# LayerNorm stage of a fused attention and FFN kernel: squares to ScalarE, normalising to VectorE, four transpose banks

## The edit

- GpSimd does no squares any more. ScalarE squares the whole tile in one activation and its accumulator gives the sum of squares.
- VectorE no longer sums squares. It forms the negative mean, and after the exponential it normalises the tile itself, as (x + (-mean)) * rstd, to bf16.
- ScalarE's order is: square of tile t, eight evacuations of tile t-1, logarithm and exponential of tile t.
- The transposes have four PSUM banks, two for even and two for odd tiles.
- Tile 0's x comes as two half-width DMAs, one issued by SyncE, one by ScalarE.

```diff
-        sq2 = [p1ctx.enter_context(nc.sbuf_tensor(f"sqscr{i}", [P, 2048], F32))
+        sqd = [p1ctx.enter_context(nc.sbuf_tensor(f"sqd{i}", [P, 4096], BF16))
                for i in range(2)]
-        tr_ps = [... nc.psum_tensor(f"tr_ps{i}", [P, 512], BF16)) for i in range(2)]
+        tr_ps = [... nc.psum_tensor(f"tr_ps{i}", [P, 512], BF16)) for i in range(4)]
...
 sync:
                     if tt >= 3:
-                        sy.wait_ge(SCA.h, p1_norm_mark[tt - 3])
-                        sy.wait_ge(PL.h, 2 * (tt - 3) + 2)
-                    sy.dma_start(out=xt[tt % 3][:], in_=x_in[tt * P:(tt + 1) * P, :])
+                        sy.wait_ge(VEC.h, p1_norm_mark[tt - 3])
+                        sy.wait_ge(SCA.h, p1_sq_mark[tt - 3])
+                    if tt == 0:
+                        sy.dma_start(out=xt[0][:, 0:2048], in_=x_in[0:P, 0:2048])
+                    else:
+                        sy.dma_start(out=xt[tt % 3][:], in_=x_in[tt * P:(tt + 1) * P, :])
...
 gpsimd (whole block gone):
-                for tt in range(NT):
-                    for h in range(2):
-                        g.tensor_tensor(sq2[h][:], xt[...half h...], xt[...half h...], ALU.mult)
...
 vector:
                     v.reduce_sum(STT(tt, 0), xt[tt % 3][:], axis=AX)
-                    v.reduce_sum(STT(tt, 7), sq2[0][:], axis=AX)
-                    v.reduce_sum(STT(tt, 9), sq2[1][:], axis=AX)
-                    v.tensor_tensor(STT(tt, 7), STT(tt, 7), STT(tt, 9), ALU.add)
-                    v.tensor_scalar_mul(STT(tt, 1), STT(tt, 0), 1.0 / 4096.0)
+                    v.tensor_scalar_mul(STT(tt, 1), STT(tt, 0), -1.0 / 4096.0)
                     v.tensor_tensor(STT(tt, 2), STT(tt, 1), STT(tt, 1), ALU.mult)
+                    v.wait_ge(SCA.h, p1_sq_mark[tt])
                     v.tensor_scalar_mul(STT(tt, 3), STT(tt, 7), 1.0 / 4096.0)
                     v.tensor_tensor(STT(tt, 3), STT(tt, 3), STT(tt, 2), ALU.subtract)
                     v.wait_ge(SCA.h, p1_ln_mark[tt])
                     v.tensor_scalar_mul(STT(tt, 8), STT(tt, 4), -0.5)
                     v.wait_ge(SCA.h, p1_exp_mark[tt])
-                    v.scalar_tensor_tensor(STT(tt, 6), STT(tt, 1), -1.0, STT(tt, 5), ...)
+                    if tt >= 2:
+                        v.wait_ge(TEN.h, p1_tr_mark[tt - 2][7])
+                    v.tensor_scalar(xnt_[tt % 2][:], xt[tt % 3][:], STT(tt, 1), STT(tt, 5),
+                                    ALU.add, ALU.mult)
...
 scalar:
+                s.dma_start(out=xt[0][:, 2048:4096], in_=x_in[0:P, 2048:4096])
                 for tt in range(NT):
                     s.wait_ge(XD[tt % 3].h, xd_mark(tt))
-                    if tt >= 2:
-                        s.wait_ge(TEN.h, p1_tr_mark[tt - 2][7])
+                    s.activation(sqd[tt % 2][:], xt[tt % 3][:], AF.Square,
+                                 accum_out=STT(tt, 7))
+                    if tt >= 1:
+                        p1_emit_evacs(s, tt - 1)      # the 8 evacuations of tile tt-1
                     s.activation(STT(tt, 4), STT(tt, 3), AF.Ln, bias=epsc[:, 0:1])
                     s.activation(STT(tt, 5), STT(tt, 8), AF.Exp)
-                    s.activation(xnt_[tt % 2][:], xt[tt % 3][:], AF.Identity,
-                                 bias=STT(tt, 6), scale=STT(tt, 5))
-                    for b4 in range(8):
-                        s.activation(dst, tr_ps[b4 % 2][:]..., AF.Copy)
+                p1_emit_evacs(s, NT - 1)
...
 tensor:
+                    pair = 2 * (tt % 2)
-                    t.wait_ge(SCA.h, p1_norm_mark[tt])
+                    t.wait_ge(VEC.h, p1_norm_mark[tt])
+                    if tt >= 2:
+                        t.wait_ge(SCA.h, p1_evac_mark[tt - 2][7])
                     for b4 in range(8):
-                        (wait for the evacuation two groups back, across tiles)
+                        if b4 >= 2:
+                            t.wait_ge(SCA.h, p1_evac_mark[tt][b4 - 2])
                         for c in range(4):
-                            t.transpose(tr_ps[b4 % 2][...], xnt_[tt % 2][...], id_sb[:])
+                            t.transpose(tr_ps[pair + b4 % 2][...], xnt_[tt % 2][...], id_sb[:])
```

More of the change, by code:

```diff
@@ L115, in build @@
         lnst = p1ctx.enter_context(nc.sbuf_tensor("lnst", [P, 80], F32))
-        tr_ps = [p1ctx.enter_context(nc.psum_tensor(f"tr_ps{i}", [P, 512], BF16)) for i in range(2)]
+        tr_ps = [p1ctx.enter_context(nc.psum_tensor(f"tr_ps{i}", [P, 512], BF16)) for i in range(4)]
         @block.gpsimd
@@ L149, in STT @@
                 return lnst[:, tt * 10 + i: tt * 10 + i + 1]
-            p1_hn_mark = [None] * NT
+            p1_sq_mark = [None] * NT
             p1_ln_mark = [None] * NT
             p1_exp_mark = [None] * NT
-            sca, vec, ten = SCA.n, VEC.n, TEN.n
-            p1_sqh_mark = [[None, None] for _ in range(NT)]
+            p1_hn_mark = [None] * NT
+            p1_evac_mark = [[None] * 8 for _ in range(NT)]
+            vec, ten = VEC.n, TEN.n
             for tt in range(NT):
+                vec += 3
                 vec += 2
[L158 to L161, removed]
                 p1_var_mark[tt] = vec
-                sca += 1
-                p1_ln_mark[tt] = sca
                 vec += 1
                 p1_hn_mark[tt] = vec
-                sca += 1
-                p1_exp_mark[tt] = sca
                 vec += 1
-                p1_nmr_mark[tt] = vec
-                sca += 1
-                p1_norm_mark[tt] = sca
+                p1_norm_mark[tt] = vec
                 for b4 in range(8):
@@ L175, in build @@
                     p1_tr_mark[tt][b4] = ten
-                sca += 8
-                p1_trev_mark[tt] = sca
+            sca = SCA.n
+            for tt in range(NT):
+                sca += 1
+                p1_sq_mark[tt] = sca
+                if tt >= 1:
+                    for b4 in range(8):
+                        sca += 1
+                        p1_evac_mark[tt - 1][b4] = sca
+                sca += 1
+                p1_ln_mark[tt] = sca
+                sca += 1
+                p1_exp_mark[tt] = sca
+            for b4 in range(8):
+                sca += 1
+                p1_evac_mark[NT - 1][b4] = sca
+            for tt in range(NT):
+                p1_trev_mark[tt] = p1_evac_mark[tt][7]
             def xd_mark(tt):
-                return 16 * (tt // 3 + 1)
+                return 16 * (tt // 3 + 1) + (16 if tt % 3 == 0 else 0)
             @block.sync
@@ L185, in _ @@
                     if tt >= 3:
-                        sy.wait_ge(SCA.h, p1_norm_mark[tt - 3])
-                        sy.wait_ge(PL.h, 2 * (tt - 3) + 2)
[L188 to L193, removed]
-                for tt in range(NT):
-                    g.wait_ge(XD[tt % 3].h, xd_mark(tt))
-                    for h in range(2):
[L197 to L203, removed]
+                        sy.wait_ge(VEC.h, p1_norm_mark[tt - 3])
+                        sy.wait_ge(SCA.h, p1_sq_mark[tt - 3])
+                    if tt == 0:
+                        sy.dma_start(out=xt[0][:, 0:2048],
+                                     in_=x_in[0:P, 0:2048]).then_inc(XD[0].h, 16)
+                        XD[0].n += 16
+                    else:
+                        sy.dma_start(out=xt[tt % 3][:],
+                                     in_=x_in[tt * P:(tt + 1) * P, :]).then_inc(XD[tt % 3].h, 16)
+                        XD[tt % 3].n += 16
             @block.vector
@@ L210, in _ @@
                     v.reduce_sum(STT(tt, 0), xt[tt % 3][:], axis=AX).then_inc(VEC.h, 1)
[L211 to L221, removed]
                     VEC.n += 1
                     v.wait_ge(VEC.h, VEC.n)
-                    v.tensor_scalar_mul(STT(tt, 1), STT(tt, 0), 1.0 / 4096.0).then_inc(VEC.h, 1)
+                    v.tensor_scalar_mul(STT(tt, 1), STT(tt, 0), -1.0 / 4096.0).then_inc(VEC.h, 1)
                     VEC.n += 1
@@ L227, in _ @@
                     v.tensor_tensor(STT(tt, 2), STT(tt, 1), STT(tt, 1), ALU.mult).then_inc(VEC.h, 1)
+                    VEC.n += 1
+                    v.wait_ge(SCA.h, p1_sq_mark[tt])
                     v.tensor_scalar_mul(STT(tt, 3), STT(tt, 7), 1.0 / 4096.0).then_inc(VEC.h, 1)
-                    v.wait_ge(VEC.h, VEC.n + 2)
+                    VEC.n += 1
+                    v.wait_ge(VEC.h, VEC.n)
                     v.tensor_tensor(STT(tt, 3), STT(tt, 3), STT(tt, 2), ALU.subtract).then_inc(VEC.h, 1)
-                    VEC.n += 3
+                    VEC.n += 1
                     assert VEC.n == p1_var_mark[tt]
@@ L237, in _, with p1_emit_evacs @@
                     v.wait_ge(SCA.h, p1_exp_mark[tt])
-                    v.scalar_tensor_tensor(STT(tt, 6), STT(tt, 1), -1.0, STT(tt, 5), ALU.mult, ALU.mult)\
-                        .then_inc(VEC.h, 1)
+                    if tt >= 2:
+                        v.wait_ge(TEN.h, p1_tr_mark[tt - 2][7])
+                    v.tensor_scalar(xnt_[tt % 2][:], xt[tt % 3][:], STT(tt, 1), STT(tt, 5),
```

(43 more changed lines are left out.)

## What the kernel has to compute

```python
def _layernorm(x, axis=-1, eps=1e-5):
    m = jnp.mean(x, axis=axis, keepdims=True)
    v = jnp.var(x, axis=axis, keepdims=True)
    return (x - m) / jnp.sqrt(v + eps)

xn = _layernorm(x, axis=-1)          # x: (2, 4096, 4096) float32
x = x + attn(xn, Wq, bq, Wk, bk, Wv, bv) + ffn(xn, weight, bias, lora_A, lora_B, ...)
# attn: softmax over heads within each token (q: 32 heads, k and v: 8), head size 128
# ffn: xn @ weight.T + bias, plus a rank-16 adapter on the batches that use one
```

## Where the time went without the edit

| what | value |
|---|---|
| time, median of 2 runs | 1618.41 us (1617.47 to 1619.35) |
| the profiled execution's own time | 1620.63 us |
| its span on the slowest core | 1619.0 us |
| spans of the eight cores | 1600.6 to 1619.0 us |
| busy: TensorE, VectorE, ScalarE, GpSimd | 1381.4, 265.0, 487.7, 269.9 us |
| VectorE busy in 50:75 and 75:100 us | 22.48 and 22.86 us |
| ScalarE busy in the same | 12.82 and 15.88 us |
| TensorE's granted clock, 0:175 us | 1.00 |
| TensorE's granted clock, 1280:1619 us | 0.58 |

### One profiled run, no edit

The page is one execution under the profiler, slowest core; times in us unless marked ns, Lnnn a source line. Parts: engine busy times, 40 slices in busy tenths (PEclk is TensorE's granted clock), DMA queues, the critical chain, the costliest instruction groups (busy, mean ns, idle before and its releaser), DMA issues.

```text
span 1619.0 us, 20327 instructions; the slowest of 8 cores (1600.6 to 1619.0 us)
## 1 busy us (share of the span) xinstructions
PE 1381.4 (85%) x8705; PEld 693.5 (43%) x8705; DVE 265.0 (16%) x292; ACT 487.7 (30%) x496; POOL 269.9 (17%) x143
## 2 busy tenths in 40 slices
PE   1226899999999999999978999999999988876562
PEld 0113344444444444444433444444444436665451
DVE  6894300000000000000000000000000005554443
ACT  2554011101100113333343332333323335554441
POOL 6450111111111111111100111011110122121232
PEclk9999999999999999999977999999999995555555
DMA  9530967777777777777765667777677779998888
GB/s 217 148 104 1 98 68 74 74 75 76 78 78 79 78 79 78 79 78 75 73 87 78 69 65 75 79 78 70 65 75 78 78 85 134 134 130 122 118 120 129
DMA packets 440727, 144.77 MB, mean 89 GB/s; under 512 B 433392, under 2 KB 433424, under 8 KB 439568
## 3 DMA queue, kind: packets, MB, share of 16 engines
q0 software_dynamic: 340160, 109.92, 63.8%
q1 hardware_dynamic: 83584, 29.36, 8.7%
q10 hardware_dynamic: 16896, 4.20, 2.3%
HBM read 207.20 MB, written 20.97 MB: 141 GB/s over the span
## 4 chain that ended last, share of the span: by engine, by line
PE 70%; issue 13%; DMA 7%; DVE 5%; POOL 3%; ACT 1%; ACTq 0%; POOLq 0%; DVEq 0%; SPq 0%
PE qk_ps L426 40%; PE f_ps L610 28%; DMA out<-xasm 2%; DVE lnst L227 1%; DMA out<-xasm_e 1%; DMA qkscr<-tsb 1%; DMA wsl<-wall 1%; POOL xasm L749 1%; DVE lnst L216 1%; PE f_ps L615 1%; DVE lnst L212 1%; PE xa_ps L441 1%; DMA xasm<-x_in 1%; DMA xt<-x_in 1%; DVE lnst L220 1%
## 5 line engine op out<-in xcount | busy, mean ns | idle before, releaser
L426 PE MATMUL qk_ps<-xnT,wsl 128*128 128x512 bf16 x3072 | 666.4, 380 | 5.9 <-DMA wsl<-wall 5.0
L426 PEld LDWEIGHTS qk_ps<-xnT,wsl 128*128 128x128 bf16 x3072 | 301.1, 98 | 370.6 <-issue 10.5
L610 PE MATMUL f_ps<-xnT,wsl 128*128 128x512 bf16 x2048 | 449.6, 380 | 1.2 <-ACT tsb L550 1.2
L610 PEld LDWEIGHTS f_ps<-xnT,wsl 128*128 128x128 bf16 x2048 | 198.3, 98 | 250.2 <-issue 17.3
L642 ACT ACTIVATE ffno<-f_ps,fb_sb 128x512 f16<-128x512 f32 x64 | 152.5, 2629 | 299.0 <-PE f_ps L615 299.0
L833 DVE RECIPROCAL rdb<-b_ps 128x16 f32<-128x16 f32 x64 | 16.1, 251 | 1172.9 <-PE b_ps L794 1172.6
L379 POOL DMA_DIRECT2D wsl<-wall x46 | 77.2, 1679 | 589.1 <-PE qk_ps L426 576.5
L819 ACT ACTIVATE ebf<-s_ps 128x512 bf16<-128x512 f32 x256 | 129.3, 619 | 132.6 <-PE s_ps L774 132.4
L774 PE MATMUL s_ps<-qst,kst 8*128 8x128 bf16 x1024 | 127.7, 299 | 37.9 <-DMA kst<-qkscr 30.5
L465 ACT ACTIVATE qsks<-qk_ps,bqss 128x512 bf16<-128x512 f32 x16 | 36.8, 2535 | 373.1 <-PE qk_ps L426 373.1
L593 POOL DMA_DIRECT2D wsl<-wall x32 | 53.6, 1676 | 457.6 <-PE f_ps L615 433.3
(11 more groups left out here) (70 smaller groups left out, 474.0 us busy)
## 6 DMA issues: line engine op xcount, KB each, us to landing
wsl<-wall POOLq DMA_DIRECT2D x80, 1024.0 KB, 9.9
xt<-x_in SPq DMA_DIRECT2D x8, 2048.0 KB, 10.8
xasm<-x_in POOLq DMA_DIRECT2D x10, 1024.0 KB, 12.8
xasm_e<-x_in POOLq DMA_DIRECT2D x6, 1024.0 KB, 14.3
out<-xasm SPq DMA_DIRECT2D x10, 512.0 KB, 8.8
out<-xasm POOLq DMA_DIRECT2D x10, 512.0 KB, 10.9
qkscr<-tsb SPq DMA_DIRECT2D x16, 256.0 KB, 2.6
out<-xasm_e SPq DMA_DIRECT2D x6, 512.0 KB, 9.5
```

What stands on the lines that cost most here:

```text
L426: mm = t.matmul(qk_ps[bank + half][:], wsl[ft % 2][:, c * P:(c + 1) * P], xnT[:, c * TPC + half * 512: c * TPC + (half + 1) * 512], start= ...
L610: t.matmul(f_ps[bank + half][:], wsl[ft % 2][:, c * P:(c + 1) * P], xnT[:, c * TPC + half * 512: c * TPC + (half + 1) * 512], start=(c == ...
```

## A guess before measuring

VectorE paced stage 1 before, ScalarE after, at 10.3 us a tile: 19.5 us start, seven periods to 91.6, 9 more to first matmul at 100.6, about 43 us sooner, less 2 for DMA: 1577 us, 8 in 10 between 1566 and 1593.

## Measured

The edit saved 2.6% of the run time.

| what | value |
|---|---|
| time after, median of 9 runs | 1576.23 us |
| time before, median of 8 runs, those beside it among them | 1617.92 us |
| ratio of the times, 95% interval | 0.9743, 0.9724 to 0.9762 |
| the profiled execution's own time and its span | 1574.25 us, 1572.5 us |
| first weight matmul, median of the eight cores, before and after | 144.35 and 100.55 us |

Runs in which the granted clock of a group of cores fell are left out of all ratios and remain in the medians, which is why the median of the kernel with GpSimd kept busy, 1632.89 us, stands above the 1621.37 us of its profiled execution.

A forecast was written before the change was run, and what follows sets the result against it.

The forecast's parts named there:

- VectorE's small operations would get short with GpSimd idle: Stage 1, VectorE: its one-column operations were expected to get short once GpSimd is idle; no size given.
- The normalisation at 2.2 us on VectorE: Stage 1, per tile: full-tile normalisation added to VectorE, estimated at 2.2 us with float32 input, from 1.27 us in bf16.
- The feared 4.42 us: Worst case for VectorE's normalisation in stage 1: as long as the sum over the same tile, giving 1590 us.
- ScalarE's tile at 10.3 us: Stage 1 pace per tile: square 3.79 us, eight evacuations 4.75 us, some 1.8 us of waits.
- The start of tile 0 at 19.5 us: Start of tile 0's normalisation: x lands at 12.1 us, then 4.4 us sum and 3 us of small steps.
- The last stretch: From tile 7's normalisation start to the first weight matmul: 9 us, against 10.6 us before.
- The forecast first matmul at 100.6 us: End of stage 1: first weight matmul starts at 100.6 us, about 43 us sooner than 144.25 us.
- The 2 us for DMA that must bring a tile every 10 us: Stage 1 loads of x: 2 us taken off the gain because DMA must bring tiles faster.
- The strongest counter-case: Matmul stages, coming sooner, get the low clock some 60 us more, costing near 55 us: 1632 us; no separate chance given.

## Afterwards

### Why the prediction was right

**The main cause.** Before, VectorE worked through a serial chain for every tile and set the pace of stage 1 at 15.46 us a tile. The change took about 9 us out of that chain by moving the squares to ScalarE's accumulator: in a tile that set the pace, two sums of 2.28 us each, one addition of 1.47 us that is no longer needed, and 3.0 us by which a one-column product had been stretched (3.19 against 0.16 us). With the normalisation moved the other way, 2.41 us were added. That leaves VectorE an estimated 8.8 us a tile (15.46 - 9.1 + 2.4), less than ScalarE's work, and ScalarE set a new pace of 9.6 us. The first weight matmul came at 100.55 instead of 144.35 us, and the kernel took 1576.23 us instead of 1617.92. With the squares alone put back on GpSimd and VectorE, everything else of the change kept, the kernel took 1637.45 us, with a period of 17.69 us.

**Both halves are needed, and neither gives half.** With the squares moved but the normalisation left on ScalarE the kernel took 1603.35 us, first matmul at 126.2 us: 18 us of the gain in stage 1. With the normalisation moved but the squares left, the first matmul came at 157.9 us: 13.6 us lost. Together they gave 43.8 us. Moving the squares took work from the engine that set the pace until ScalarE, now with square, evacuations and normalisation, set it at 13.73 us; moving the normalisation then took 3.8 us from ScalarE, and VectorE had room for it.

**That VectorE's small operations would get short with GpSimd idle** was stated as an expectation, without a reason or a price. It holds, and GpSimd's work is shown to be the reason: with all else as in the kernel after, and GpSimd merely busy on a scratch of its own, two-input one-column operations grew from 0.16 to 2.52 and 3.58 us, the float32-to-bf16 normalisation from 2.41 to 4.76 us, and the first matmul moved from 100.55 back to 145.3 us.

**The normalisation at 2.2 us on VectorE**, estimated from a bf16 operation of 1.27 us on the same length, took 2.41 us. The feared 4.42 us, which would have led to 1590 us, did not come. The Trainium skill, "VectorE: DVE Perf Modes", section "The perf-mode tier table", puts `tensor_scalar` on float32 in SBUF at twice the basic rate and `tensor_reduce` at the basic rate. The trace agrees: 4096 columns took 2.41 us to normalise, with bf16 output, and 4.41 us to sum.

**ScalarE's tile at 10.3 us** was the term most off: 9.6 us measured. Square with accumulator was 3.8 us as priced and the evacuations 4.75 us; the waits, put at 1.8 us around logarithm, exponential and the first bank, were 9.6 - 3.8 - 4.75 = about 1.1 us. They also lay in part elsewhere: ScalarE waited three times 0.34 us for transposes between its pairs of evacuations, and not for the first bank. Over seven tiles that is near 5 us too slow a forecast.

**The start of tile 0 at 19.5 us** came at 18.0, but then something not foreseen stood in the way: the transposes wait for all seven small loads, whose last landed at 26.1 us, and in the kernel before this lay hidden, since tile 0 was normalised only from 29.7 us. So tile 1's normalisation started 15.3 us after tile 0's, and not 9.6. With a wait for the identity matrix alone, which lands at 15.0 us, the first matmul came at 96.05 instead of 100.55 us. So two errors met: the period made seven tiles 5 us too long, and this wait of 4.5 us was left out. The last stretch, from tile 7's normalisation to the first weight matmul, was put at 9 us and took 9.3 us. The forecast first matmul at 100.6 us, or 102.6 us with the 2 us for DMA, against 100.55 us measured, was in part luck.

**The 2 us for DMA that must bring a tile every 10 us** were paid as 1.67 us of ScalarE's wait for tile 4's x on the slowest core. On the other cores tile 4 came 0 to 1.2 us late, so 2 us was too much for the median.

**The strongest counter-case**, a lower granted clock in the matmul stages, did not happen: 1.00, 0.97 and 0.55 in three stretches from the first weight matmul before, 0.99, 0.97 and 0.56 after, that is 2.4 GHz for the weights' products and near 1.2 GHz in the attention, both times.

**The four banks**, not priced in the forecast, brought nothing: with two the kernel took 1575.38 us, first matmul at 100.1 us. Within a tile the transposes alternate between two banks in both kernels. What the split first load is worth was not tried alone. Tile 0's x had landed by 11.4 us in the profiled execution, by 12.1 us in the kernel before, but only by 12.7 us with the wait of its own for the identity matrix, where the load is split too. With the squares alone put back, the split load kept, tile 0's normalisation started at 29.45 us, against 29.7 us before. So the split is at most a small part of the gain.

### What to carry to other kernels

Write down each engine's work per tile, and move work only as far as the next engine's pace: a move that costs 14 us by itself was worth 26 us once the other had been made. Look for one-column operations of microseconds in the rows by line; if their ends fall on the ends of GpSimd's operations, try the kernel with GpSimd's work moved elsewhere, even if it is useful work. And when the first tile gets faster, look again at what its consumers wait for, since a load that was early enough may not be any more.

### What the runs showed of the hardware that was not expected

- A GpSimd product over SBUF holds VectorE operations with two SBUF inputs, down to one column, until it ends: 0.16 us became 2.52 and 3.58 us, and in the kernel before two such operations ended within 0.02 us of GpSimd's. Sums (4.41 us) and one-input column operations (0.15 us) went by unharmed. The Trainium skill, "SBUF — State Buffer", section "SBUF: two separate sides", says that a VectorE operation in a mode that uses two ports, or one with two SBUF inputs beside a GpSimd operation that reads SBUF, and the GpSimd operation exclude each other, and that the one which comes second waits for the whole instruction of the first. The trace agrees, with the two-input operations and with the normalisation, the one-input operation that ran at twice the rate. GpSimd's product both read and wrote SBUF here, and which of the two matters was not tried apart.
- It works in both directions: the normalisation, 2.41 us by itself, took 4.76 us (56.73 to 61.49 us), and a GpSimd product issued in that time took 5.46 us instead of 3.60 (it ended at 64.94 us, so it was issued at about 59.5 us).
- The size of the held operation does not matter, only when it comes. Each such operation can cost up to 3.6 us here, so their number in the serial chain counts, not their work.
- Seven loads of at most 32 KB, issued one after another from 1.6 to 5 us by GpSimd, landed from 15.0 to 26.1 us beside loads of x of 2 MB, at 263 GB/s in all in the first 25 us. That the x traffic delays them was not tested.
